# Attention with random features: the heads' angle matmuls on separate halves of TensorE's rows, output products between projections

### What does this kernel compute?

```python
def _phi(x, rf, m):
    norms_sq = jnp.sum(x * x, axis=-1, keepdims=True)
    proj = jnp.einsum('bhtd,md->bhtm', x, rf)          # the angles, m = 256
    scale = jnp.exp(-norms_sq * 0.5) / math.sqrt(m)
    return jnp.concatenate([jnp.cos(proj), jnp.sin(proj)], axis=-1) * scale

Q, K, V = (heads(wq), heads(wk), heads(wv))            # x @ w.T, 16 heads of 64
Qf = _phi(Q, rf, m)
Kf = _phi(K, rf, m)
KV = jnp.einsum('bhnd,bhnv->bhdv', Kf, V)
QKV = jnp.einsum('bhnd,bhdv->bhnv', Qf, KV)
K_sum = jnp.sum(Kf, axis=2)
Z = jnp.maximum(jnp.einsum('bhnd,bhd->bhn', Qf, K_sum)[..., None], 1e-06)
out = (QKV / Z).transpose(0, 2, 1, 3).reshape(B, T, D)
```

### Which lines change?

The angle matmuls of a head read the 64 rows of `kt` or `qt` and of `bd` that are its own, with the row position given (0 or 64); those of the two heads alternate and write to different banks. A key unit is now one head of two tiles (256 columns each) instead of two heads of one tile; so are the products with the values. Key angles are issued for two units at a time behind the products. Query units go through both heads of a feature block before the next block. The query part has seven steps instead of eight, and a chunk's two output products stand in one step, as pieces of `Q_PLAN` between pieces of projection.

```diff
--- before.py
+++ after.py
@@ -593,13 +593,14 @@
                   [("p", 0, 2, 0, 12)], [("p", 0, 2, 12, MM), ("w", 1, 0)],
                   [("w", 1, 1), ("n", 0)], [("w", 2, 0), ("w", 2, 1)]]
         Q_PLAN = [[("p", 1, 0, 0, 12)],
-                  [("p", 1, 0, 12, MM)],
-                  [("p", 1, 1, 0, MM)],
-                  [("p", 1, 2, 0, MM), ("o", 0)],
-                  [("n", 1), ("p", 2, 0, 0, MM)],
-                  [("p", 2, 1, 0, 12), ("o", 1)],
-                  [("p", 2, 1, 12, MM), ("v", 0), ("w", 0, 0)],
-                  [("p", 2, 2, 0, MM), ("v", 1), ("w", 0, 1), ("v", 2), ("o", 2)]]
+                  [("p", 1, 0, 12, MM), ("p", 1, 1, 0, 12)],
+                  [("p", 1, 1, 12, 18), ("out", 0, 0), ("p", 1, 1, 18, MM), ("p", 1, 2, 0, 12), ("out", 0, 1),
+                   ("p", 1, 2, 12, MM)],
+                  [("n", 1), ("p", 2, 0, 0, MM), ("o", 0)],
+                  [("p", 2, 1, 0, 8), ("out", 1, 0), ("p", 2, 1, 8, 16), ("out", 1, 1), ("p", 2, 1, 16, MM)],
+                  [("p", 2, 2, 0, 12), ("o", 1)],
+                  [("v", 0), ("out", 2, 0), ("p", 2, 2, 12, MM), ("v", 1), ("out", 2, 1), ("w", 0, 0), ("w", 0, 1),
+                   ("v", 2), ("o", 2)]]
         START = [("w", 1, 0), ("w", 1, 1), ("w", 2, 0), ("w", 2, 1), ("w", 0, 0), ("w", 0, 1),
                  ("p", 1, 0, 0, MM), ("p", 1, 1, 0, MM), ("p", 1, 2, 0, MM), ("n", 1),
                  ("p", 2, 0, 0, MM), ("p", 2, 1, 0, MM), ("p", 2, 2, 0, MM), ("v", 0), ("v", 1), ("v", 2)]
@@ -660,7 +661,7 @@
 
         def units():
 
-            return [(c, h, m) for c in range(3) for h in range(2) for m in range(2)]
+            return [(c, h, m) for c in range(3) for m in range(2) for h in range(2)]
 
         @block.sync
         def _(sp):
@@ -790,7 +791,7 @@
                         act.wait_ge(s_out, j * 6 + 2 * (c - 1) + h + 1)
                     sincos(NT + n, P, size, qf[:, h, 2 + m, 0:size], qf[:, h, m, 0:size])
 
-                for i in range(8):
+                for i in range(7):
                     for n in (2 * i, 2 * i + 1):
                         if n < 12:
                             rounded(NT + n, P, chunk(units()[n][0])[1])
@@ -918,12 +919,9 @@
                 for h in range(2):
                     ins = nc.vector.tensor_copy(kvt[:, h, :], acc[h][0:DV, :])
                 ins.then_inc(s_kvc, 1)
-                for i in range(8):
+                for i in range(7):
                     if i < 6:
                         remainder(NT + 2 * i, P, chunk(i // 2)[1])
-                    if i >= 2:
-                        scaled(i // 2 - 1, i % 2)
-                    if i < 6:
                         remainder(NT + 2 * i + 1, P, chunk(i // 2)[1])
                     if i == 0:
                         dve.wait_ge(s_kvt, j + 1)
@@ -932,7 +930,10 @@
                                                         acc[h][:, 0:NF * DV])
                         ins.then_inc(s_kve, 1)
                     for piece in Q_PLAN[i]:
-                        read(j, piece)
+                        if piece[0] == "out":
+                            scaled(*piece[1:])
+                        else:
+                            read(j, piece)
 
         @block.tensor
         def _(pe):
@@ -1035,17 +1036,25 @@
             with pe.Fori(0, JP) as j:
 
                 pe.wait_ge(s_lo[1], j * 3 + 3)
-                def k_angles(t):
-                    free_fea(j, UNIT[t])
+                def k_angles(pair):
+
+                    free_fea(j, UNIT[2 * pair])
+                    free_fea(j, UNIT[2 * pair + 1])
                     for a, (pk, pr) in enumerate(PASSES):
-                        ins = nc.tensor.matmul(fea[UNIT[t] % 3][0:TR, :], kt[:, pk, t * TR:(t + 1) * TR],
-                                               bd[:, pr, :], start=(a == 0), stop=(a == 2))
-                    ins.then_inc(s_fea, 1)
+                        for i in range(2):
+                            t = 2 * pair + i
+                            for h in range(2):
+                                rows = slice(DH * h, DH * h + DH)
+                                ins = nc.tensor.matmul(fea[UNIT[2 * pair + h] % 3][0:TR, i * M:(i + 1) * M],
+                                                       kt[rows, pk, t * TR:(t + 1) * TR],
+                                                       bd[rows, pr, h * M:(h + 1) * M],
+                                                       start=(a == 0 and i == 0), stop=(a == 2),
+                                                       tile_position=(DH * h, 0), skip_group_check=True)
+                                if a == 2 and i == 1:
+                                    ins.then_inc(s_fea, 1)
 
                 k_angles(0)
                 for t in range(NT + 2):
-                    if t + 1 < NT:
-                        k_angles(t + 1)
                     if t >= 2:
                         s = t - 2
                         if s == 0:
@@ -1053,25 +1062,32 @@
                             pe.wait_ge(s_vl, j * 3 + 3)
                             pe.wait_ge(s_norm, j * 6 + 6)
                         pe.wait_ge(s_kl, j * NT + s + 1)
-                        for h in range(2):
+                        for i in range(2):
                             for a, (pv, pk) in enumerate(((vh, kh), (vh, kl), (vl, kh))):
-                                ins = nc.tensor.matmul(acc[h][0:DV, :], pv[:, s, h, :],
-                                                       pk[s % 2][:, :, h * M:(h + 1) * M],
-                                                       start=(s == 0 and a == 0), stop=(s == NT - 1 and a == 2))
+                                ins = nc.tensor.matmul(acc[s % 2][0:DV, :], pv[:, s - s % 2 + i, s % 2, :],
+                                                       pk[s % 2][:, :, i * M:(i + 1) * M],
+                                                       start=(s < 2 and i == 0 and a == 0),
+                                                       stop=(s >= NT - 2 and i == 1 and a == 2))
                         ins.then_inc(s_kv, 1)
+                    if t % 2 == 0 and t + 2 < NT:
+                        k_angles(t // 2 + 1)
                     for piece in K_PLAN[t]:
                         do(j, piece)
 
-                def angles(c, h):
+                def angles(c, m):
                     o, size = chunk(c)
-                    for m in range(2):
-                        n = NT + 4 * c + 2 * h + m
-                        free_fea(j, UNIT[n])
-                        for a, (pr, pq) in enumerate(PASSES):
-                            ins = nc.tensor.matmul(fea[UNIT[n] % 3][:, 0:size],
-                                                   bd[:, pr, h * M + m * P:h * M + m * P + P], qt[:, pq, o:o + size],
-                                                   start=(a == 0), stop=(a == 2))
-                        ins.then_inc(s_fea, 1)
+                    n = NT + 4 * c + 2 * m
+                    free_fea(j, UNIT[n])
+                    free_fea(j, UNIT[n + 1])
+                    for a, (pr, pq) in enumerate(PASSES):
+                        for h in range(2):
+                            rows = slice(DH * h, DH * h + DH)
+                            ins = nc.tensor.matmul(fea[UNIT[n + h] % 3][:, 0:size],
+                                                   bd[rows, pr, h * M + m * P:h * M + m * P + P],
+                                                   qt[rows, pq, o:o + size],
+                                                   start=(a == 0), stop=(a == 2), tile_position=(DH * h, 0))
+                            if a == 2:
+                                ins.then_inc(s_fea, 1)
 
                 def output(c, h):
                     nt = CH[c][1]
@@ -1079,7 +1095,7 @@
                         pe.wait_ge(s_kve, j + 1)
                     else:
                         pe.wait_ge(s_norm, j * 6 + 6 + 2 * (c - 1) + h + 1)
-                    pe.wait_ge(s_sc, j * NU + NT + 4 * c + 2 * h + 4)
+                    pe.wait_ge(s_sc, j * NU + NT + 4 * c + 6)
                     for i in range(nt):
                         for f in range(NF):
                             ins = nc.tensor.matmul(acc[h][0:TR, i * DV:(i + 1) * DV], qf[:, h, f, i * TR:(i + 1) * TR],
@@ -1088,13 +1104,14 @@
 
 
                 pe.wait_ge(s_lo[0], j * 3 + 6)
-                for i in range(8):
-                    if i >= 2:
-                        output(i // 2 - 1, i % 2)
+                for i in range(7):
                     if i < 6:
                         angles(i // 2, i % 2)
                     for piece in Q_PLAN[i]:
-                        do(j, piece)
+                        if piece[0] == "out":
+                            output(*piece[1:])
+                        else:
+                            do(j, piece)
                     if i == 0:
 
                         pe.wait_ge(s_kvc, j + 1)
```

### What does the profiler show before the change?

One profiled execution on the slowest core, in us unless ns is written; L12 is line 12 of the kernel. 1 busy time (PEld: TensorE's weight loads), 2 busy tenths in 40 slices (PEclk: granted clock), 3 DMA queues, 4 the chain that ended last, 5 costly groups with the idle time before them and its releaser, 6 DMA issues. The chain is left out here.

```text
span 1719.8 us, 29476 instructions
## 1 busy us (share of the span) xinstructions
PE 1444.4 (84%) x9824; PEld 1180.9 (69%) x9825; DVE 1004.1 (58%) x1994; ACT 732.4 (43%) x1161; POOL 142.5 (8%) x248
## 2 busy tenths in 40 slices
PE   1887888849999999999999999999859960799994
PEld 1676766637796978879697796878748750666662
DVE  4776766644637375473755638465376647455553
ACT  2323232234646555564565646555320004254453
POOL 3343433400000000000000000000000000000000
PEclk9999899979999999999999999999979985899997
DMA  4212222160000000000000001000164444112221
GB/s 129 79 58 83 66 62 83 59 210 1 26 10 31 11 27 24 27 24 0 27 24 27 24 0 38 13 27 24 41 187 145 144 137 188 66 65 77 77 77 48
DMA packets 48899, 106.16 MB, mean 62 GB/s; under 512 B 15138, under 2 KB 29388, under 8 KB 48485
## 3 DMA queue, kind: packets, MB, share of 16 engines
q1 hardware_dynamic: 48868, 105.79, 18.9%
HBM read 73.93 MB, written 31.85 MB: 62 GB/s over the span
## 5 line engine op out<-in xcount | busy, mean ns | idle before, releaser
L1003 PE MATMUL a_psg<-a_x,a_wt 128*128 128x500 f32 (+1 forms) x1872 | 400.8, 365 | 14.5 <-DVE a_x L868 12.4
L1003 PEld LDWEIGHTS a_psg<-a_x,a_wt 128*128 128x128 f32 x1872 | 322.9, 196 | 73.6 <-issue 17.4
L879 DVE SCALAR_TENSOR_TENSOR a_r<-a_u,a_psf 125x512 f32<-125x512 f32 (+2 forms) x176 | 110.6, 628 | 184.5 <-ACT a_u L765 184.3
L367 DVE TENSOR_SCALAR n_ohs<-n_iotas,n_edget 125x1256 bf16<-125x1256 int16 x236 | 130.3, 552 | 66.4 <-issue 51.5
L765 ACT ACTIVATE a_u<-a_psf,a_cround 125x512 f32<-125x512 f32 (+2 forms) x176 | 112.7, 645 | 120.7 <-PE a_psf L1071 104.1
L1085 PEld LDWEIGHTS a_psa<-a_kv,a_qf 128*125 128x125 f32 x1280 | 145.3, 189 | 1.9
L1085 PE MATMUL a_psa<-a_kv,a_qf 128*125 128x65 f32 x1280 | 145.1, 271 | 0.0
L454 PE MATMUL n_psa<-n_ohd,n_ohs 125*128 125x75 bf16 x2320 | 108.0, 208 | 34.9 <-DVE n_ohd L370 31.1
L454 PEld LDWEIGHTS n_psa<-n_ohd,n_ohs 125*128 125x128 bf16 x2320 | 95.6, 104 | 42.3 <-DVE n_ohd L370 40.4
L1333 PE MATMUL o_pso<-o_wt,o_oh 128*125 128x512 f32 x480 | 116.9, 403 | 4.1 <-DVE o_oh L1262 4.1
L274 ACT ACTIVATE n_sums<-n_psa 125x375 f32<-125x375 f32 x100 | 43.0, 482 | 179.5 <-PE n_psa L460 176.3
(11 more groups left out here) (264 smaller groups left out, 2246.5 us busy)
## 6 DMA issues: line engine op xcount, KB each, us to landing
f_araw<-at_scr SPq DMA_DIRECT2D x12, 610.4 KB
at_scr<-n_at SPq DMA_DIRECT2D x50, 122.1 KB
n_xin<-in_x_dram SPq DMA_DIRECT2D x12, 500.0 KB
o_of<-o_scr SPq DMA_DIRECT2D x12, 500.0 KB, 15.1
o_x<-in_x_dram SPq DMA_DIRECT2D x12, 500.0 KB
f_xin<-x_scr SPq DMA_DIRECT2D x12, 500.0 KB
a_wraw<-in_wk_dram SPq DMA_DIRECT2D x10, 512.0 KB, 3.6
a_wraw<-in_wv_dram SPq DMA_DIRECT2D x10, 512.0 KB, 3.6
```

Source lines behind the costliest of these rows:

```text
L367: nc.vector.tensor_scalar(oh_s[par][:, h, :], iota_s[:, :], edge_t[:, 0, bass.ds(c, 1)], None, ALU.is_equal)
L879: nc.vector.scalar_tensor_tensor(out=r, in0=u, scalar=ROUND, in1=fea[UNIT[n] % 3][0:rows, 0:size], op0=ALU.subtract, op1=ALU.subtract).the ...
L1003: ins = nc.tensor.matmul(bank[:, 0:size], wt[:, m, pw, k, :], xa[:, px, k, o:o + size], start=(n == 0), stop=(n == MM - 1))
```

### How long did it take before?

| | before |
|---|---|
| time, median of 3 (lowest to highest) | 1723.28 us (1723.13 to 1723.98) |
| profiled execution: its own time | 1721.55 us |
| profiled execution: span | 1719.8 us |
| mean granted TensorE clock | 0.934 |
| TensorE matmuls busy | 1444.4 us (84%) |
| weight loads busy | 1180.9 us (69%) |
| VectorE busy | 1004.1 us (58%) |
| ScalarE busy | 732.4 us (43%) |

### What was expected?

The prediction took TensorE to bound the kernel where the change acts; savings of 26 (query angles) + 8 (clock) + 4 (key-part waits) = 38 us gave 1685 us, range 1660 to 1712.

### What happened to the run time?

New time over old: 1.0232, so slower.

The changed kernel takes 1764.98 us (median of 4, 1758.64 to 1766.64) against 1723.63 us: 2.3% slower, ratio 1.0232, 95% interval 1.0205 to 1.0259.

The account below looks back on a forecast made before the run.

Parts of the forecast that it names:

- query angles: Query part: two heads' 64-row matmuls run together, saving 3.3 us a pass, about 26 us over eight passes.
- TensorE bounds the loop: Attention loop: TensorE sets the time where the change acts, 102 us a pass, with no gap in the query part.
- Two half-height matmuls overlap, down to a floor of 0.11 us each: Query angles: two heads overlap, but 0.11 us per instruction limits it, so six matmuls take 0.67 us instead of 1.44.
- The key angles save nothing: Key part: twelve 256-column matmuls replace six of 512; at 0.11 us apiece they cost what they cost now.
- The new key wait costs about 1 us a pass, less than the old waits give back: Key part: second pair waits for unit 0 to be read, but earlier issue shortens low-part waits; net 4 us saved.
- Output products cut apart keep the clock up: Query part: projections between output products remove most of the slow clock behind the norms; 13 us at best, 8 counted.
- The strongest way to end slower: Angles: halves do not overlap, 88 groups drain TensorE twice, 30 us more less 8 of clock: 1745 us; slower overall 0.09.

### Why was the prediction wrong?

The forecast was 1685 us, 38 us faster; the kernel got 41 us slower. The main cause of the slowdown is a wait that the forecast's sum did not have: of TensorE for ScalarE, ahead of the output products. With the heads paired, the features of a chunk come in the order first head, second head, first head, second head, and each chunk's first output product waits until all four units have gone through ScalarE. What it reads is there after three. TensorE, which had hardly a gap in the query part, now stood still 20.7 us there. With that wait cut to three units, and nothing else changed, the kernel took 1727.1 us instead of 1765.0 (1736.0 as the median of all ten executions): no wait of the output products was left, and the time with TensorE's clock at its lower level went from 85.3 to 34.1 us in the profiled executions. So 29 to 38 of the 41 us hang on that wait and the lower clock that comes with it.

It does not explain the whole miss. Even then the kernel was no faster than before (ratio 1.0026, 0.9988 to 1.0064), where 38 us were forecast. In its profiled execution, with no more low clock than before, the angles saved 38.9 us of the loop; the waits that were left, above all of the key angles for VectorE, took 21.2 us more than before, and some 14 us went elsewhere, for the greater part by the gaps told below.

The loop's 42.7 us add up as follows, from the two traces:

| term | forecast | measured |
|---|---|---|
| query angles | -26 us | -20.1 us |
| key angles | 0 | -19.5 us |
| TensorE's waits | output products: 0; key part, with its new wait: -4 | +41.7 us: output products +20.7, key part +16.5 (28.3 new, 11.8 less of the old), output transposes +6.8, others -2.3 |
| clock | -8 us | +24 us, an estimate (47.8 us more at half speed, each costing half; 44.5 of them in the key parts) |
| gaps beside groups of half-height matmuls (those that read 64 of the 128 rows), and the rest | not in the sum | +17 us (the remainder) |

Point by point:

- *TensorE bounds the loop.* It held only as long as its program never waited for the other engines. In the query part nothing else was near its limit (VectorE busy 26 of a pass's 60 us), but the order of the features is a matter of latency, not of busy time. This is the step that failed: the sum priced matmuls, put the wait of the output products at nothing without a reason, and did not follow which features they need, and when ScalarE has them.
- *Two half-height matmuls overlap, down to a floor of 0.11 us each.* The overlap is right, the floor is not what limits it. Six of 500 columns fell from 1.44 to 0.88 us, not to 0.67. But in the trace the two heads' matmuls start within 0.01 us of each other and a pair follows the last by 0.23 us, as one full-height matmul does: the overlap is full, and 0.2 us of the 0.88 lie at the two ends of the group. The Trainium skill (TensorE: Matmul & The Clock Gate, Part 3) has matmuls on different row groups run at the same time; the trace agrees. The Trainium skill, on the same page (Why this matters for your kernels), has a single matmul over 32 rows take as long as one over 128. Here, with 64 rows and no overlap, the trace shows the same: the starts lie 0.12 us apart at either height. That six took 0.91 us against 0.71 comes from the ends.
- *The key angles save nothing.* Wrong in the good direction: twelve of 256 columns took about 0.9 us (748.29 to 749.20 in the changed kernel), 0.075 us each, below the supposed floor of 0.11, and a pair every 0.12 us inside the group. That floor had been read from another kind of matmul. The loop's key angles fell from 59.8 to 40.3 us. That all angles together, less the gaps beside them, came near the 26 us of the forecast (39.6 us saved, some 17 lost) is luck: the keys' saving and the gaps' cost are of nearly one size, and both were absent from its sum.
- *The new key wait costs about 1 us a pass, less than the old waits give back.* The old waits gave back 11.8 us, as counted on; what was mis-sized is the new one: 3.5 us a pass instead of 1, 28.3 in all. Issuing a pair behind the projections instead took 24.5 us of it away and put 22.3 us ahead of the products with the values; the kernel took 1773.9 us. The changed key part alone was 20.2 us slower although its angles saved 22.4 us, since TensorE waited 16.1 us more and 41.0 us more of the loop ran at the lower clock.
- *Output products cut apart keep the clock up.* Where TensorE does not wait, this was right: the 24 projections behind the norms fell from 7.25 to 5.70 us, and with the output wait shortened no query part of the profiled execution had any low clock left. In the changed kernel the clock fell elsewhere: behind a wait of 1.16 us for the output product eight projections took 3.68 us in one pass and 2.06 in the next, and behind a wait of 2.06 us in the key part twelve took 4.11 instead of 3.01. The forecast took the waits and the clock for separate terms.
- *The strongest way to end slower* named no overlap and a drain at each change of row addressing, 1745 us. The overlap was there; the gaps were too, some 0.1 us on each side of a group and 0.2 within it. If each of the 88 groups had them, that would be about 17 us beside the groups, as much as the remainder of the table, and up to as much again within them, an estimate; the forecast had priced them at 30 us, but only in this rival and not in its sum. With key units issued singly, half height took 1734.6 us against 1724.1 at full height. Yet with all matmuls of the changed kernel at full height it took 1782.1 us: the row addressing pays 17 us net, and was not what made it slow.

What stays open: what share of the low clock is due to the waits and what to the half-height matmuls. Both bring it. In the changed kernel's order the key parts had 52.0 us of it with half height and 14.1 with full height at nearly the same waits, but the query parts 33.3 and 61.0 us; without any added wait, half height in the key part brought 17.1 us more. A new order of the key part alone moved it too: with the key angles behind the projections the unchanged query parts had 57.5 us instead of 33.3. It also varies between executions of one kernel (the kernel with the shorter output wait ran from 1712.8 to 1742.9 us, with mean clocks of 0.933 and 0.917), so a profiled execution gives it only roughly.

### What carries over to other kernels?

Before pricing a cheaper operation on the busiest engine, list for each moved piece what it waits for and when that is ready: an engine without a gap can get gaps when an order changes, and each may cost twice, by itself and by the clock behind it. When the order of producers changes, set each wait to what its reader needs: one unit too many cost 29 to 38 us here. When a rival explanation prices a cost and nothing speaks against it, the cost belongs in the sum. And a floor per instruction holds for the shape that it was read from.

### What did the runs show of the hardware that was not expected?

- Two matmuls on rows 0-63 and 64-127 ran in the time of one: in the changed kernel's trace their starts lie within 0.01 us, and a pair follows the last by 0.12 us with 256 columns and by 0.23 us with 500, as single full-height matmuls do.
- Each group of half-height matmuls between full-height ones brought about 0.1 us on each side and 0.2 us within it: 0.91 against 0.71 us for six, and 1.56 against 1.37 us for six projections between two groups.
- The granted clock fell to its lower level for a stretch behind waits of only 1 to 2 us in an otherwise full program; behind the same waits in another pass it stayed at full speed (query parts of 66.7 us at a clock of 0.91 and of 61.3 us at 1.00). Where it falls can move by an edit elsewhere: a new order of the key angles took the unchanged query parts from 33.3 to 57.5 us of low clock.
